# Shift rows split out of PSUM in the second stage, carried as three rows everywhere, and statistics and normalised tiles one place earlier

### What does this kernel compute?

```python
x = x + attn_a(layernorm(x))      # causal mask, biases
x = x + ffn(layernorm(x))         # two classes of tokens, masked_attn for each
x = x + attn_b(layernorm(x))      # rotary q and k, heads over the 16 sequences
x = x + ffn(layernorm(x))

def masked_attn(tok_mask):
    key_mask = concatenate([ones((Bx, REG)), tok_mask])
    l = where(key_mask, logits, -inf)
    return einsum('bhqk,bhkd->bhqd', softmax(l), v)
```

### What was edited?

`ROWS` grows from 100 to 101: the shift has three rows in every stage, with one transfer of 48 short rows instead of 32. In the first, third and fourth stage the middle part is zero, and the transposition has 48 columns. In the second stage (`split_late`) the negative maxima are transposed as they are, in float32, 16 columns, and VectorE splits them on the way out of PSUM: a copy of 16 x 128 to bfloat16, then the subtraction, both into `shift_rows`; the middle 16 rows stay zero. TensorE then waits for the maxima themselves. `neg_max` has two buffers, `class_t` becomes an alias of `cls`, two memsets are added. The statistics and the normalisation of the next stage come one place earlier.

```diff
-ROWS = PARTS + 4
+ROWS = PARTS + 5
-NXT_STATS_AT = {(6, 0): 0, (6, 2): 1, (7, 0): 2, (7, 1): 3, (7, 2): T}
-NXT_NORMALISE_AT = {(8, 1): 0, (8, 2): 1, (8, 3): 2, (9, 0): 3}
+NXT_STATS_AT = {(6, 0): 0, (6, 2): 1, (6, 3): 2, (7, 0): 3, (7, 1): T}
+NXT_NORMALISE_AT = {(8, t): t for t in range(T)}
+def split_late(s):
+    return has_next(s) and STAGES[s + 1] == ROTARY
-        neg_max = sb("neg_max", [P, G, T])
-        shift_parts = sb("shift_parts", [P, 2, G * T], BF16)
-        shift_rows = sb("shift_rows", [2 * G * T, P], BF16)
+        neg_max = sb("neg_max", [P, 2, G, T])
+        shift_parts = sb("shift_parts", [P, 3, G * T], BF16)
+        shift_rows = sb("shift_rows", [3 * G * T, P], BF16)
-        class_t = sb("class_t", [P, 2, P], BF16)
+        class_t = cls[:, 0:2, :].bitcast(BF16)
+            nc.vector.memset(shift_parts[:, 1, :], 0.0).then_inc(preset, 1)
+            nc.vector.memset(shift_rows[:, :], 0.0).then_inc(preset, 1)
@@ maximum
-                if h % G == 0 and t == 0 and (h or not B.first):
-                    shift_ready.wait(dve, B + (0 if h else -1), (h // G - 1) % NG)
+                g = h // G
+                if h % G == 0 and t == 0 and (g >= 2 or not B.first):
+                    turn_full.wait(dve, B + (0 if g >= 2 else -1), "sh", (g - 2) % NG)
@@ shift
-                nc.vector.tensor_tensor(shift_parts[:, 1, :], nm, shift_parts[:, 0, :],
+                nc.vector.tensor_tensor(shift_parts[:, 2, :], nm, shift_parts[:, 0, :],
@@ take_turn "sh", VectorE
-                    nc.vector.tensor_copy(shift_rows[:, :], turn_b[0:2 * G * T, :]).then_inc(turn_free.sem, 1)
+                    if split_late(B.s):
+                        rows, high = turn_ps[0:G * T, 0:P], shift_rows[0:G * T, :]
+                        nc.vector.tensor_copy(high, rows).then_inc(shift_high.sem, 1)
+                        dve.wait_ge(shift_high.sem, shift_high.after(B, i))
+                        nc.vector.tensor_tensor(shift_rows[2 * G * T:3 * G * T, :], rows, high,
+                                                ALU.subtract).then_inc(turn_free.sem, 1)
+                    else:
+                        nc.vector.tensor_copy(shift_rows[:, :], turn_b[0:3 * G * T, :]).then_inc(turn_free.sem, 1)
@@ body, VectorE
-                        if t == T - 1 and m and m[1] % G == G - 1:
+                        if t == T - 1 and m and m[1] % G == G - 1 and not split_late((B + m[0]).s):
                             shift(B + m[0], m[1] // G)
@@ shift_dma
-                act.dma_start(q_stack[B.n % 2][SHIFT:SHIFT + 2, G * g:G * g + G, :],
+                act.dma_start(q_stack[B.n % 2][SHIFT:SHIFT + 3, G * g:G * g + G, :],
@@ turn "sh", TensorE
-                    pe.wait_ge(shift_ready.sem, shift_ready.after(B, i))
+                    if split_late(B.s):
+                        pe.wait_ge(max_done.sem, max_done.after(B, G * i + G - 1, T - 1))
+                    else:
+                        pe.wait_ge(shift_ready.sem, shift_ready.after(B, i))
-                    last = nc.tensor.transpose(turn_b[0:2 * G * T, :],
-                                               shift_parts[:, :, :].rearrange("p a c -> p (a c)"), ident_b[:, :])
+                    if split_late(B.s):
+                        last = nc.tensor.transpose(turn_ps[0:G * T, 0:P],
+                                                   neg_max[:, i % 2, :, :].rearrange("p h t -> p (h t)"), ident[:, :])
+                    else:
+                        last = nc.tensor.transpose(turn_b[0:3 * G * T, :],
+                                                   shift_parts[:, :, :].rearrange("p a c -> p (a c)"), ident_b[:, :])
```

More of the change, by code:

```diff
@@ L428, in hybrid_blocks @@
         shift_high = Count(sem("shift_high"), steps_of(*shift_args))
-        shift_ready = Count(sem("shift_ready"), steps_of(*shift_args))
+        shift_ready = Count(sem("shift_ready"), steps_of(
+            lambda s, b: [t for t in per_group_shift(s, b) if not split_late(Batch(s, b + t[0]).s)],
+            lambda s: [] if split_late(s) else [(0, (0,))]))
         shift_in = Count(sem("shift_in"), steps_of(*shift_args), 16)
@@ L564, in hybrid_blocks @@
             loads.append((k_stack[i][PARTS:ROWS, :, :], consts["ones"].unsqueeze(1).broadcast_to([ROWS - PARTS, H, L])))
-        PRESETS = 2 + 1 + 2 + 1
+        PRESETS = 2 + 3 + 2 + 1
         def rest_in(eng):
@@ L897, in maximum @@
                 bank = sm[sm_full.position(B, h, t) % 2]
-                nc.vector.tensor_reduce(neg_max[:, h % G, t:t + 1], bank[:, 0:n], AX.X, ALU.max,
+                nc.vector.tensor_reduce(neg_max[:, g % 2, h % G, t:t + 1], bank[:, 0:n], AX.X, ALU.max,
                                         negate=True).then_inc(max_done.sem, 1)
@@ L906, in shift @@
                     turn_full.wait(dve, B + (0 if g else -1), "sh", (g - 1) % NG)
-                nm = neg_max[:, :, :].rearrange("p h t -> p (h t)")
+                nm = neg_max[:, g % 2, :, :].rearrange("p h t -> p (h t)")
                 nc.vector.tensor_copy(shift_parts[:, 0, :], nm).then_inc(shift_high.sem, 1)
                 dve.wait_ge(shift_high.sem, shift_high.after(B, g))
-                nc.vector.tensor_tensor(shift_parts[:, 1, :], nm, shift_parts[:, 0, :],
+                nc.vector.tensor_tensor(shift_parts[:, 2, :], nm, shift_parts[:, 0, :],
                                         ALU.subtract).then_inc(shift_ready.sem, 1)
@@ L1037, in first @@
                         take_turn(B + 1, *BESIDE_MAXIMA[h])
-                    if h == G - 1:
+                    if h == G - 1 and not split_late(B.s):
                         shift(B, 0)
```

### What does the profiler show before the change?

How to read it: one execution, slowest core, us unless ns; L and a number is a source line. 1 busy time by engine, 2 the same in 40 slices (tenths; PEclk the granted TensorE clock), 3 DMA queues, 4 the chain that set the end, 5 groups by cost and what they waited for, 6 DMA issues and landing times.

```text
span 4587.8 us, 70665 instructions
## 1 busy us (share of the span) xinstructions
PE 4295.0 (94%) x26116; PEld 1911.1 (42%) x26116; DVE 3130.3 (68%) x6572; ACT 2505.1 (55%) x3362; POOL 1657.8 (36%) x922
## 2 busy tenths in 40 slices
PE   5999999999889999999999999999999699999999
PEld 2555555555423433343443333333333233333333
DVE  3655656555376777677777776777766388888886
ACT  2555555555445555555555566566666266666665
POOL 3356565554513443535445243343343300000000
PEclk8999999999989999999999999999999799999999
DMA  5454454544332434343343443443443233333331
GB/s 155 135 174 140 153 163 135 178 142 131 110 96 80 127 99 120 90 124 107 103 123 104 123 129 91 127 120 96 132 113 102 87 85 92 89 94 92 91 93 39
DMA packets 302610, 525.56 MB, mean 115 GB/s; under 512 B 58360, under 2 KB 236476, under 8 KB 285884
## 3 DMA queue, kind: packets, MB, share of 16 engines
q1 hardware_dynamic: 259772, 485.39, 36.6%
q10 hardware_dynamic: 42496, 35.66, 2.4%
HBM read 317.30 MB, written 201.46 MB: 113 GB/s over the span
## 4 chain that ended last, share of the span: by engine, by line
PE 77%; DVE 17%; issue 3%; POOL 1%; DMA 1%; SPq 1%; ACT 1%; DVEq 0%; POOLq 0%
PE o_ps L1266 18%; PE scores L1227 17%; DVE neg_max L898 12%; PE scores_t L1245 11%; PE turn_ps L1298 10%; PE turn_ps L1272 6%; PE turn_ps L1352 5%; PE turn_ps L1305 5%; PE turn_ps L1310 1%; DVE xn L866 1%; PE scores L1230 1%; PE scores_t L1248 1%; PE turn_ps L1316 1%; DVE shift_parts L908 1%; DVE bn L848 1%
## 5 line engine op out<-in xcount | busy, mean ns | idle before, releaser
L898 DVE TENSOR_REDUCE neg_max<-scores 128x1 f32<-128x512 f32 (+3 forms) x4096 | 2454.4, 634 | 1113.2 <-PE scores L1227 679.6
L1096 ACT ACTIVATE probs<-scores_t 128x1024 f32<-128x1024 f32 (+2 forms) x2048 | 1850.9, 943 | 1106.6 <-PE scores_t L1245 870.9
L1227 PE MATMUL scores<-k_stack,q_stack 98*128 98x512 bf16 (+4 forms) x4096 | 1287.5, 369 | 108.1 <-DVE neg_max L898 48.6
L1245 PE MATMUL scores_t<-q_stack,k_stack 100*128 100x512 bf16 (+3 forms) x4096 | 1028.7, 362 | 3.3 <-DMA q_stack<-shift_rows 2.7
L1266 PE MATMUL o_ps<-probs,values 128*32 128x512 f32 (+1 forms) x8192 | 1012.4, 565 | 0.1
L1227 PEld LDWEIGHTS scores<-k_stack,q_stack 96*128 96x128 bf16 (+1 forms) x4096 | 360.4, 97 | 1306.9 <-DVE neg_max L898 993.3
L1245 PEld LDWEIGHTS scores_t<-q_stack,k_stack 100*128 100x128 bf16 x4096 | 393.7, 98 | 447.5 <-issue 119.0
L750 POOL TENSOR_TENSOR parts<-qk_f,parts 128x1024 bf16<-128x1024 f32 x128 | 273.1, 2133 | 487.8 <-ACT parts L1142 464.2
L770 POOL TENSOR_TENSOR sim_inv<-sim_parts,minus_half 128x64 f32<-128x64 f32 x32 | 337.7, 10552 | 197.1 <-DVE sim_parts L979 197.1
L763 POOL TENSOR_TENSOR x_res<-x_res,o_bias_s 128x1024 f32<-128x1024 f32 x32 | 75.6, 2364 | 915.1 <-DMA x_res<-x_after 915.1
L718 POOL TENSOR_SCALAR var_eps<-mean_var 128x4 f32<-128x4 f32 x64 | 14.7, 230 | 963.4 <-DVE mean_var L855 963.4
(11 more groups left out here) (113 smaller groups left out, 4095.1 us busy)
## 6 DMA issues: line engine op xcount, KB each, us to landing
q_stack<-q_parts SPq DMA_DIRECT2D x1536, 64.0 KB, 2.7
values<-v_stage SPq DMA_DIRECT2D x64, 1024.0 KB, 4.0
values<-values SPq DMA_DIRECT2D x64, 1024.0 KB, 6.2
k_parts<-parts SPq DMA_DIRECT2D x192, 256.0 KB, 2.7
q_parts<-parts SPq DMA_DIRECT2D x192, 256.0 KB, 4.4
k_stack<-k_parts SPq DMA_DIRECT2D x256, 192.0 KB, 3.2
k_stack<-k_parts SPq DMA_DIRECT2D x256, 128.0 KB, 3.2
x_after<-x_res ACTq DMA_DIRECT2D x48, 512.0 KB, 2.9
```

Source lines behind the costliest of these rows:

```text
L898: nc.vector.tensor_reduce(neg_max[:, h % G, t:t + 1], bank[:, 0:n], AX.X, ALU.max, negate=True).then_inc(max_done.sem, 1)
L1096: nc.scalar.activation(probs[c][:, h % G, 0:n], st[i][:, 0:n], ACT.Exp).then_inc(exp_done.sem, 1)
L1227: last = nc.tensor.matmul(bank[:, 0:n], q[0:r, h, t * P:(t + 1) * P], k[0:r, h, 0:n], start=True, stop=kind != CAUSAL)
L1245: last = nc.tensor.matmul(st[i][:, off:off + L - q0], k[0:ROWS, h, kt * P:(kt + 1) * P], q[0:ROWS, h, q0:L], start=True, stop=kind != CAUSAL)
```

### How fast was the old version?

| | us |
|---|---|
| median of 3 runs | 4595.83 (4589.55 to 4609.39) |
| profiled execution, own time | 4589.67 |
| its span, first to last instruction | 4587.8 |

### What happened to the run time?

Run time went down by 1.5%.

| | before | after |
|---|---|---|
| median, us | 4597.68 (4 runs, 4589.55 to 4609.39) | 4535.45 (4 runs, 4524.57 to 4540.23) |
| ratio | | 0.9853, 95% interval 0.9825 to 0.988 |
| profiled execution: own time, span | 4589.67, 4587.8 | 4534.74, 4532.9 |
| mean granted clock | 0.979 | 0.978 |

The change is 1.5% faster: 4535.45 us in the median, where 4542 was forecast. The profiled span fell by 54.9 us, for a forecast of 54; the medians lie 62 us apart.

What follows compares the result with a forecast made beforehand. TensorE, 94% busy, was taken as the bound, so only stalls in its chain counted. Terms 26.5 + 21 + 33.7 - 10 - 17 = 54 us gave a forecast median of 4542 us, range 4512 to 4580.

Steps and rivals of the forecast that it cites:

- Stalls of the second stage, 47.5: CAST and subtraction held beside GpSimd in slots 14 and 2, with clock dips: 26.5 and 21 us to be won.
- The pair, -10: Second stage: copy and subtraction out of PSUM cost 0.41 us more than the old copy; 10 us lost, range 4 to 16.
- Slot 10: Second stage: the new pair loses 0.13 us a body there, 2 us in all, most of it being won back.
- The float32 transposition: Second stage, 16 columns: between 0 and 0.1 us each, 0 to 6 us in all, taken as 0.
- The 2 us in slot 0: Second stage: possible loss because the copy of the register queries meets another GpSimd instruction; 2 us in all.
- Tiles, 33.7: Earlier statistics and normalised tiles shorten TensorE's waits in the first three stages: 19.2, 8.9 and 5.6 us won.
- Third row, -17: First, third and fourth stage: 48-column transposition costs 0.09 us on the mean, 191 times; 17 us lost, bounds 0 to 44.
- let it pass whole: The 0.09 us per 48-column transposition counts fully, since VectorE waits for the next score tile at most places.
- Transfer, 0: The shift transfer carries 12 KB for 8 and was taken to cost 0 us.
- dips of the clock in new places: A sign that the prediction is wrong: TensorE's clock falling at places where it did not before.
- What would show it: The forecast's list of signs in the new profile by which it would prove right or wrong.
- The distance of 0.4 to 0.5 in slot 14: Second stage, a sign of being right: the transposition comes 0.4 to 0.5 us behind its score tile.

Runs made afterwards that it cites:

- e5: The changed kernel itself, unaltered, measured again as a yardstick beside other kernels: 4535.04 us, ratio 0.9833 to before.
- e9: The kernel before, with GpSimd leaving out its rotation and splitting of the third stage's queries and keys: 4536.88 us, ratio 0.9838 to before.
- e1: The kernel before with only the two new tables that move statistics and normalised tiles: 4576.85 us, ratio 0.9934 to before.
- e6: The changed kernel with the third row and 48-column transposition in the second stage alone: 4523.72 us, ratio 0.9807 to before.
- e4: The kernel before with a third row of zeros sent, but still 32 columns transposed and copied: 4602.94 us, ratio 0.9986 to before.

### Why the prediction held, step by step

- *The whole*: right in mechanism, and near in number partly by luck. The terms measure 47.9 + 34.4 - 9.8 - 12 = 60.5 us in the profiles, not 54. Some 8 us of that were lost where nothing was forecast: 4.3 in the first break, 3.6 in the first two bodies of the third stage, which grew by 1.6 together instead of shrinking by 2.0. The forecast also stands on one fast profile of before: against the medians the change gains 62 us here and 78 in e5.
- *Stalls of the second stage, 47.5*: right in place, cause and size for the profiled run; 47.9 in e9, 75 by the medians. One reading was loose: in slot 2 it is the subtraction that takes over 2 us, six times; the CAST ahead of it takes 0.7 in four of them.
- *The pair, -10*: the sum was right (0.37 + 0.38 - 0.10 over 15 bodies is 9.8), two terms of it were not. Slot 10 was put at 0.13, "since most of the pair is won back there"; it lost 0.38, since L1321 waits for the bank there and not for the maxima. The float32 transposition was put at 0; from the score tile's weights (1554.81 above) to the first matmul of L1286 (1555.24) there are 0.43 us with it, 0.52 before (0.42 + 0.10), so it wins the 0.10 of slot 2. The 2 us in slot 0 did not come: slots 0 and 1 give 7.03 for 7.02.
- *Tiles, 33.7*: 1.23 x 16 + 0.60 x 15 + 0.41 x 14 (slots 8 and 9 together) = 34.4 by slots, 30 in e1. Right.
- *Third row, -17*: the mechanism and the 0.09 were right, and what failed is "let it pass whole". In 75 of the 191 places of before both do start together, and there L1286 now comes some 0.15 us later; over the 190 places that both traces have, the distance grew by 0.092 us on the mean, 17.4 in all. But only 12 us reach the bodies (11 in e6). Third stage, slot 10, before and after:

```profile
2838.61 0.23 PE L1316 MATMUL turn_ps<-ident_b,shift_parts 128*32 128x128 bf16 x1
...
2838.64 1.06 PE L1266 MATMUL o_ps<-probs,values 128*32 128x512 f32 x8
```

```profile
2789.18 0.24 PE L1343 MATMUL turn_ps<-ident_b,shift_parts 128*48 128x128 bf16 x1
...
2789.35 1.07 PE L1286 MATMUL o_ps<-probs,values 128*32 128x512 f32 x8
```

  Of these 0.14 us the slot keeps 0.08 (4.32 to 4.40); slot 6 of that stage keeps nothing of 0.16 (4.98 both times).
- *Transfer, 0*: right, e4. (The memsets at the start, put at 0 with it, are two and not three.)
- Not in the sum, though "dips of the clock in new places" stood among the signs of being wrong: in the first break TensorE's granted clock is 0.67 between 1212 and 1224 us after and 1.00 before, though that body began only 3 us earlier. The output projections there (before, then after) are busy for 7.6 us instead of 4.0:

```profile
L1352 PE MATMUL turn_ps<-wo_causal,att_t 128*128 128x256 f32 x16 | 4.0, 392 | 1.5 <-DVE x_res L970 0.8 <-ACT att_t L1154 0.7
```

```profile
L1379 PE MATMUL turn_ps<-wo_causal,att_t 128*128 128x256 f32 x16 | 7.6, 653 | 1.5 <-DVE x_res L990 0.8 <-ACT att_t L1174 0.7
```

  That is why the first stage grew though its bodies shrank by 0.11. e5, the same kernel, has this break body at 140.5 us instead of 143.6, and over all profiles it lies between 137 and 147 in no order of the changes; so at least 3 of the 4.3 us belong to the run and not to the change. Why the clock falls earlier in one execution than in another stays open.
- *What would show it*: bodies of 69.9 at a clock of 1.00, the wait of 0.2 and the wait of L1379 came as said. The distance of 0.4 to 0.5 in slot 14 did not: it is 0.07, since the transposition no longer waits for anything behind the maximum. The third-stage body shrank by 1.02, not 0.8.

### What carries over to other kernels?

A small VectorE instruction between SBUF tiles can cost ten times its length where GpSimd works beside it (1.67 us for 0.17); reading from PSUM avoids it, but costs extra, so do it only where GpSimd is there (here two of four places, 12 us). Not every long instruction matters: in slot 13 of the first stage the CAST takes 1.43 us in 14 bodies, before and after, and TensorE's matmuls wait 0.2 us for it in all. Look for the wait and not for the length. A layout made for one stage (three rows, 48 columns) should not be given to the others: here this was 11 us. A profiled run of a kernel with irregular stalls is one sample: here the profile showed 47.9 us of loss in the second stage and the medians 75 in the whole.

### What did the runs show of the hardware?

- A float32 transposition with 16 columns behaves as a wide one. Its matmul starts 0.23 us after that of the 128-column score tile ahead of it (whose weights, and matmul, start at 1554.81), where L1266 starts 0.32 after one; L1286 follows 0.20 us later, 0.07 before its end, where it follows a 32-column one after 0.10. By the Trainium skill ("TensorEngine Tiling (Array Packing)", section "Key Properties") a switch of mode drains the array; for 48 and 128 columns ahead of 32 the rows agree (0.07 before the end each time). The same page of the Trainium skill, section "Restrictions", says that column tiling disables transpose mode for float32 input; the rows agree with that too, in that this transposition has its gap behind it and none ahead.
- The CAST of one SBUF input was blocked just as the two-input subtraction was: 1.67 us beside GpSimd's L752, 0.174 in all 60 of e9. Out of PSUM it was not, 0.27 inside L760.
- Not every GpSimd instruction blocks. Beside the power L770 (64 columns, 10.6 us, both inputs in SBUF) CAST and subtraction take their 0.174 us, 28 times each, in the first and the third stage; beside L752, L754 and L763 (1024 columns, 2.1 to 2.3 us) they are held up to 2.3. Before, first stage; what makes the difference was not tested:

```profile
445.47 10.56 POOL L770 TENSOR_TENSOR sim_inv<-sim_parts,minus_half 128x64 f32<-128x64 f32 x1 [3.33 <-DVE sim_parts L979]
...
453.04 0.17 DVE L908 CAST shift_parts<-neg_max 128x16 bf16<-128x16 f32 x1
...
453.24 0.17 DVE L910 TENSOR_TENSOR shift_parts<-neg_max,shift_parts 128x16 bf16<-128x16 f32 x1
```
